# The second layer of a graph network in blocks of 1024 rows instead of 512

### What does this kernel compute?

```
# second layer, for each of two heads i (K = 2), on h = relu(layernorm(x)):
x_norm = _ln(h, g1, b1)
hh = x_norm @ ff0_w[i].T
s_src = hh @ attn_w[i, :c];  s_dst = hh @ attn_w[i, c:]
e = leaky_relu(s_src[:, None] + s_dst[None, :])
e = where(mask, e, NEG)
att = softmax(e, axis=1) @ hh + h
att = _ln(att, g2, b2)
h_next = h_next + elu(att @ ff1_w[i].T) / K
# x = x + h_next
```

### What was edited?

The second layer runs in 8 blocks of 1024 rows. Sixteen accumulators of 129 columns lie three to a bank in six banks, and each bank is copied out as soon as its last matmul is done. The weight instructions are 1024 rows wide; the ring still has four tiles, over the memory of the first layer's two rings. The row factors are made once for all rows, turned with two transposes, packed, stored, and broadcast to all partitions per block by a DMA. In the epilogue ScalarE scales, sums, squares and normalises, in 64 operations of 128 columns a block; VectorE keeps the residual, small ops and the ELU sum; GpSimd keeps one power and the loads.

```diff
-LAG1 = 2
+UNR1 = 4
+TPB1 = 8
...
+        ep_sb = sb("ep_sb", [P, (EBUF + PRING) * 2 * BLK])
+        p1 = ep_sb[:].rearrange("p (r k n) -> p r k n", r=PRING, k=K)
...
-        def acc1(k, t):
-            return acc[:, 2 * k + t // 2, (t % 2) * VW:(t % 2 + 1) * VW]
+        def acc1(i):
+            return acc[:, i // 3, (i % 3) * VW:(i % 3 + 1) * VW]
...
+            def load_mask1(b, q):
+
+                sp.dma_start_transpose(m_sb[:, ds(q % MBUF, 1)].rearrange("p m c n -> p (m c n)")
+                                       .rearrange("p (c n) -> p c n", n=BLK1),
+                                       mask_d[ds(b * BLK1, BLK1), ds(q * (UNR1 * P // 2), UNR1 * P // 2)])\
+                    .then_inc(mask_in, 16)
...
-                chain(pool.tensor_tensor(ta, oc[:, :, 0:D], bc(rl[:], KT), ALU.mult))
-                    pool.tensor_tensor(ta[:, k * TPB:(k + 1) * TPB], ta[:, k * TPB:(k + 1) * TPB], hb[:],
...
-                chain(pool.tensor_tensor(ta, ta, bc(es2[:, :, 0], KT), ALU.subtract))
-                pool.tensor_tensor(tb, ta, bc(erstd[:], KT), ALU.mult).then_inc(ln1_done, 1)
...
+            pool.wait_ge(w_packed, 1)
+            pool.dma_start(w_d, w_words).then_inc(w_out, 16)
+            pool.wait_ge(w_out, 16)
+            load_weights(0)
+            load_weights(1)
             stores_landed(NB)
-            with pool.Fori(0, NB - 1) as blk:
-                epilogue1(blk + 1, blk)
-            last1(NB, NB - 1)
+            pool.wait_ge(pv_done, S1)
+            load_h1(0)
+            load_x1(0)
+            for n in range(1, NB1 + 1):
+                if n + 1 < NB1:
+                    pool.wait_ge(p_made, S1 // 2 + n * NT)
+                    load_weights(n + 1)
+                if n < NB1:
+                    pool.wait_ge(att_done, n)
+                    load_h1(n)
+                pool.wait_ge(avar_done, n)
+                pool.tensor_tensor(arstd[:], avar[:], neg_half1[:], ALU.pow).then_inc(arstd_done, 1)
+                if n < NB1:
+                    pool.wait_ge(ob_done, 2 * n)
+                    load_x1(n)
...
+                act.activation(wnat[:, k, :], v1[:, :, K * VW + k], ACT.Exp, bias=bias1[:, 1, k:k + 1],
+                               scale=1.0 - SLOPE).then_inc(factors_done, 1)
...
+            def sums1(n):
+
+                for i in range(BANKS):
+                    if i < BANKS - 1:
+                        act.wait_ge(bank_done, (n - 1) * (BANKS - 1) + i + 1)
+                    else:
+                        act.wait_ge(pv_done, S1 + n * NT)
+                    lo, hi = 3 * i, min(3 * i + 3, KT)
+                    act.copy(oc1_flat[:, lo * VW:hi * VW], acc[:, i, 0:(hi - lo) * VW]).then_inc(sums1_out, 1)
+
+            def att_sums(n):
+
+                act.wait_ge(sums1_out, n * BANKS)
+                act.wait_ge(rl1_done, n)
+                for i in range(KT):
+                    act.activation(ta[:, i, :], oc1[:, i, 0:D], ACT.Copy, scale=rl1[:, i:i + 1])\
+                        .then_inc(scaled_done, 1)
+                act.wait_ge(att_done, n)
+                for i in range(KT):
+                    act.activation(junk[:, i, :], ta[:, i, :], ACT.Copy, accum_out=asum[:, i:i + 1])\
+                        .then_inc(asum_done, 1)
+                act.wait_ge(asum_done, n * KT)
+                act.activation(amean[:], asum[:], ACT.Copy, scale=-1.0 / D).then_inc(amean_done, 1)
+                act.wait_ge(amean_done, n)
+                for i in range(KT):
+                    act.activation(junk[:, i, :], ta[:, i, :], ACT.Square, bias=amean[:, i:i + 1],
+                                   accum_out=asq[:, i:i + 1]).then_inc(asq_done, 1)
+
+            def att_norm(n):
+                act.wait_ge(ashift_done, n)
+                for i in range(KT):
+                    act.activation(ta[:, i, :], ta[:, i, :], ACT.Identity, bias=ashift[:, i:i + 1],
+                                   scale=arstd[:, i:i + 1]).then_inc(ln1_done, 1)
                 for k in range(K):
-                    normalised(lnT[:, k, :], aux[:, k, :], 2).then_inc(attT_done, 1)
-                act.wait_ge(ymin_done, n)
-                act.activation(yexp, ymin, ACT.Exp).then_inc(yexp_done, 1)
-                act.wait_ge(ob_done, n)
-                act.dma_start(out_t[:, ds((n - 1) * (TPB // 2), TPB // 2), :], two(ob)).then_inc(out_stored, 16)
-                wait_here(act, out_stored, n * 16)
-
-            w_block(0)
-            act.wait_ge(factors_done, 2 * K)
+                    act.wait_ge(attT_psum, (n - 1) * K + k + 1)
+                    normalised(lnT[:, k, :], aux[:, :, :].rearrange("p b n -> p (b n)"), 2).then_inc(attT_done, 1)
+
+            def elu_exp(n):
+                for i in range(2):
+                    m = 2 * (n - 1) + i + 1
+                    act.wait_ge(y_mm, m)
+                    act.activation(yexp.rearrange("p t k d -> p (t k d)"), aux[:, :, :].rearrange("p b n -> p (b n)"),
+                                   ACT.Relu, scale=-1.0).then_inc(yneg_done, 1)
+                    act.wait_ge(yneg_done, m)
+                    act.activation(yexp, yexp, ACT.Exp, scale=-1.0).then_inc(yexp_done, 1)
+                    act.wait_ge(ob_done, m)
+                    row = (n - 1) * BLK1 + i * HALF * P
+                    act.dma_start(out[row:row + HALF * P, :].rearrange("(t p) d -> p t d", p=P), ob[i])\
+                        .then_inc(out_stored[i], 16)
...
+            def pack_w():
+
+                dve.wait_ge(w_T, 1)
+                dve.tensor_scalar(w_half[:, 1], w_T_psum, WTOP, DOWN, ALU.min, ALU.mult).then_inc(w_hi, 1)
+                dve.wait_ge(w_hi, 1)
+                dve.scalar_tensor_tensor(out=w_half[:, 0], in0=w_T_psum, scalar=WTOP, in1=w_half[:, 1],
+                                         op0=ALU.min, op1=ALU.subtract).then_inc(w_packed, 1)
...
             def turn1(b, q):
-                for u in range(UNR):
-                    jt = q * UNR + u
+                for u in range(UNR1):
+                    jt = q * UNR1 + u
                     s = b * NT + jt + S1
                     if u == 0:
-                        dve.wait_ge(mask_in, (NB * NQ + b * NQ + q + 1) * 16)
+                        dve.wait_ge(mask_in, (NB * NQ + b * NQ1 + q + 1) * 16)
                     dve.wait_ge(pv_done, s - PRING + 1)
                     for k in range(K):
                         ins = dve.scalar_tensor_tensor(
-                            out=p_sb[:, u % PRING, k, :], in0=w_pair[:, k, :],
+                            out=p1[:, u, k, :], in0=w_pair[b % 2][:, k, :],
                             scalar=c_pair[:, k, ds(jt, 1)], in1=mask_at(q, u), op0=ALU.max, op1=ALU.mult)
                     ins.then_inc(p_made, 1)
...
+            def add_rows(n):
+
+                dve.wait_ge(scaled_done, n * KT)
+                dve.wait_ge(h1_back, n * 16)
+                both = ta.rearrange("p (k t) d -> p k (t d)", k=K)
+                rows = hb1.rearrange("p (o t) d -> p o (t d)", o=1).to_broadcast([P, K, BLK1])
+                dve.tensor_tensor(both, both, rows, ALU.add).then_inc(att_done, 1)
+
+            def deviations1(n):
+
+                dve.wait_ge(asq_done, n * KT)
+                dve.tensor_scalar(avar[:], asq[:], 1.0 / D, LN_EPS, ALU.mult, ALU.add).then_inc(avar_done, 1)
+            def shifts1(n):
+
+                dve.wait_ge(arstd_done, n)
+                dve.tensor_tensor(ashift[:], amean[:], arstd[:], ALU.mult).then_inc(ashift_done, 1)
+
+            def elu_half(n, i):
+
+                m = 2 * (n - 1) + i + 1
+                dve.wait_ge(yexp_done, m)
+                flat = yexp.rearrange("p t k d -> p (t k d)")
+                dve.scalar_tensor_tensor(out=flat, in0=aux[:, :, :].rearrange("p b n -> p (b n)"), scalar=0.0, in1=flat,
                                          op0=ALU.max, op1=ALU.add).then_inc(elu_done, 1)
-                dve.wait_ge(elu_done, n)
-                dve.tensor_tensor(esum, elu[:, :, 0, :], elu[:, :, 1, :], ALU.add).then_inc(esum_done, 1)
-                dve.wait_ge(esum_done, n)
-                dve.wait_ge(xm_done, n)
-                dve.scalar_tensor_tensor(out=ob, in0=esum, scalar=1.0 / K, in1=xb[:], op0=ALU.mult,
-                                         op1=ALU.add).then_inc(ob_done, 1)
+                dve.wait_ge(elu_done, m)
+                dve.scalar_tensor_tensor(out=esum, in0=yexp[:, :, 0, :], scalar=-float(K), in1=yexp[:, :, 1, :],
+                                         op0=ALU.add, op1=ALU.add).then_inc(esum_done, 1)
+                dve.wait_ge(esum_done, m)
+                dve.wait_ge(x1_back, n * 16)
+                if n > 1:
+                    dve.wait_ge(out_stored[i], (n - 1) * 16)
+                dve.scalar_tensor_tensor(out=ob[i], in0=esum, scalar=1.0 / K, in1=xb1[:, i * HALF:(i + 1) * HALF, :],
+                                         op0=ALU.mult, op1=ALU.add).then_inc(ob_done, 1)
+
```

(173 more changed lines are left out.)

202 lines of the change are left out of this document (64 added, 138 removed).

### Where does the old version spend its time?

The page is one execution under the profiler, slowest core; times in us unless marked ns, Lnnn a source line. Parts: engine busy times, 40 slices in busy tenths (PEclk is TensorE's granted clock), DMA queues, the critical chain, the costliest instruction groups (busy, mean ns, idle before and its releaser), DMA issues.

```text
span 3247.3 us, 96445 instructions
## 1 busy us (share of the span) xinstructions
PE 2952.4 (91%) x40715; PEld 2523.1 (78%) x40715; DVE 3021.4 (93%) x4100; ACT 1340.1 (41%) x1564; POOL 728.7 (22%) x611
## 2 busy tenths in 40 slices
PE   3999999999999999999589888998889988999887
PEld 3766667776666677676589888998889888998887
DVE  5899999999999999999799999999999999999997
ACT  6777777777777777777520000000000000000000
POOL 7033332223333322222001122011210112111220
PEclk9999999999999999999899999999999999999998
DMA  8777777788778777773122222222222222222220
GB/s 135 99 90 106 99 101 97 99 98 105 101 104 104 100 102 94 101 102 63 46 52 50 53 57 57 63 50 47 59 61 57 55 49 57 63 57 42 62 50 21
DMA packets 597706, 244.39 MB, mean 75 GB/s; under 512 B 545664, under 2 KB 558464, under 8 KB 597376
## 3 DMA queue, kind: packets, MB, share of 16 engines
q0 software_dynamic: 39424, 83.96, 23.5%
q1 hardware_dynamic: 538496, 138.71, 21.9%
q10 hardware_dynamic: 19456, 16.79, 2.0%
HBM read 293.87 MB, written 79.77 MB: 115 GB/s over the span
## 4 chain that ended last, share of the span: by engine, by line
DVE 49%; PE 39%; issue 4%; DMA 3%; ACT 2%; POOL 2%; SPq 0%; POOLq 0%; DVEq 0%; ACTq 0%
DVE p_sb L929 32%; PE acc L1071 13%; PE acc L1053 12%; PE acc L1039 11%; DVE p_sb L798 6%; DVE e_sb L808 6%; DMA m_sb<-mask_scratch 2%; DMA mask_scratch<-in_adj_dram 1%; DVE es L757 1%; ACT e_sb L626 1%; PE aux L1137 1%; PE aux L1120 1%; DVE v_raw L953 1%; DVE es L760 1%; DVE v L918 1%
## 5 line engine op out<-in xcount | busy, mean ns | idle before, releaser
L1071 PE MATMUL acc<-v,p_sb 128*128 128x129 f16 (+1 forms) x24576 | 1446.6, 220 | 169.9 <-DVE p_sb L929 168.2
L1071 PEld LDWEIGHTS acc<-v,p_sb 128*128 128x128 f16 x24576 | 1424.4, 114 | 190.4 <-DVE p_sb L929 179.9
L929 DVE SCALAR_TENSOR_TENSOR p_sb<-v_raw,xT_hi,m_sb 128x512 f32<-128x512 f32 x2048 | 1479.4, 797 | 21.6 <-PE acc L1071 21.0
L1053 PEld LDWEIGHTS acc<-v_raw,p_sb 128*128 128x128 f16 x12288 | 737.6, 98 | 192.9 <-issue 62.0
L1053 PE MATMUL acc<-v_raw,p_sb 128*128 128x129 f16 (+1 forms) x12288 | 794.1, 220 | 39.3 <-DVE p_sb L798 38.9
L808 DVE TENSOR_TENSOR e_sb<-e_sb,m_sb 128x1024 f32<-128x1024 f32 x512 | 672.1, 1313 | 128.1 <-ACT e_sb L626 125.7
L626 ACT ACTIVATE e_sb<-acc,beta_n,beta_s 128x1024 f32<-128x1024 f32 x512 | 617.1, 1205 | 251.6 <-PE acc L1039 223.3
L798 DVE TENSOR_TENSOR p_sb<-e_sb,p_sb 128x1024 f16<-128x1024 f32 x512 | 661.7, 1292 | 0.0
L634 ACT CAST p_sb<-e_sb 128x1024 f16<-128x1024 f32 x512 | 530.6, 1036 | 73.0 <-DVE e_sb L808 68.0
L1039 PE MATMUL acc<-xT_hi,xT_lo 128*128 128x512 f16 x1024 | 388.2, 379 | 0.0
L1039 PE MATMUL acc<-xT_lo,xT_hi 128*128 128x512 f16 x1024 | 388.1, 379 | 0.0
(11 more groups left out here) (133 smaller groups left out, 1250.3 us busy)
## 6 DMA issues: line engine op xcount, KB each, us to landing
mask_scratch<-in_adj_dram POOLq DMA_DIRECT2D x64, 1024.0 KB, 15.3
v_raw<-src_scratch ACTq DMA_DIRECT2D x16, 512.0 KB, 4.4
v<-in_x_dram SPq DMA_DIRECT2D x8, 512.0 KB, 6.3
m_sb<-mask_scratch SPq DMA_TRANSPOSE x256, 4.2
xb<-in_x_dram ACTq DMA_DIRECT2D x16, 256.0 KB, 7.6
x_scratch<-xb POOLq DMA_DIRECT2D x16, 256.0 KB, 2.7
h_scratch<-hb POOLq DMA_DIRECT2D x16, 256.0 KB, 3.5
xb<-x_scratch POOLq DMA_DIRECT2D x16, 256.0 KB, 3.4
```

What stands on the lines that cost most here:

```text
L929: ins = dve.scalar_tensor_tensor(out=p_sb[:, u % PRING, k, :], in0=w_pair[:, k, :], scalar=c_pair[:, k, ds(jt, 1)], in1=mask_at(q, u), op0 ...
L1053: ins = pe.matmul(acc0(t), tile_columns(p_16[:, r, wh, s * BLK:(s + 1) * BLK], t), v0[:, ds((q * UNR + u) * (2 * VP) + vh * VP, VW)], star ...
L1071: ins = pe.matmul(acc1(k, t), p_half[:, u % PRING, k, :, 1 - wh] .rearrange("p (c n s) -> p c s n", c=TPB // 2, s=2)[:, t // 2, t % 2, :], ...
```

### How fast was the old version?

| what | value |
|---|---|
| time, median of 3 runs | 3249.7 us (3249.44 to 3250.44) |
| the profiled execution: time, span | 3249.32 us, 3247.3 us |
| TensorE matmul busy | 2952.4 us (91%) |
| VectorE busy | 3021.4 us (93%) |
| ScalarE busy | 1340.1 us (41%) |
| GpSimd busy | 728.7 us (22%) |
| mean granted TensorE clock | 0.991 |
| line 929 (weights of the second layer) on VectorE | 2048 instructions, 1479.4 us |
| line 1071 (their matmuls) on TensorE | 24576 matmuls, 1446.6 us |

### What was predicted before the run?

VectorE was taken to bound the second layer, with TensorE the bound after: its stage falls from 1,639 to 1,485 us, gaining 154; the end gives back 24, net -130, so 3,120 us (3,095 to 3,165).

### Did it help?

The kernel now needs 4.8% less time.

The time fell from 3249.89 us (3249.44 to 3250.44) to 3093.11 us (3092.65 to 3094.16), medians of four runs each: a ratio of 0.9518, interval 0.9501 to 0.9534, 157 us less. The profiled execution took 3094.16 us, its span is 3092.3 us.

A forecast was written before the change was run, and what follows sets the result against it.

The forecast's parts named there:

- the sum of TensorE's stage: Second layer's matmuls, first to last: floor 1,425 us plus fp32 matmuls, block ends, clock and lead, 1,485 us instead of 1,639.
- The pace of the matmuls: Second layer on TensorE: 58.0 ns each with weights ready, so 24,576 matmuls have a floor of 1,425 us.
- The seven epilogues' fp32 matmuls: Epilogues inside the second layer's stage: 336 fp32 matmuls at 0.125 us add 42 us on TensorE.
- 17 us set aside without a row: TensorE's stage: seven block ends add about 1 us each, low clock at the start and lost lead some 10.
- VectorE's need: Second layer: 1,024 weight instructions at 1.313 us, 1,345 us; with the remaining work some 1,425 us, under TensorE's 1,485.
- The end behind the last of these matmuls: After the second layer's last matmul: 1,024 rows in one chain, about 50 us instead of 26, 24 more.
- The start changes by a few us: Between the two layers: the start changes by a few us at most.
- large operations leave too: Second layer's epilogue: GpSimd's large operations leave as well; no size was given.
- The way to a slower kernel: Weight instructions at 1.64 us for 1024 columns: VectorE needs 1,755 us, time about 3,390 us; chance of slower 0.08.

### Why was the prediction right in its direction and too high in its time?

The main cause of the measured outcome: the second layer was bound by VectorE, and is now bound by TensorE, which runs without a hole at its own pace. The stretch from the first to the last of its matmuls fell from 1638.7 to 1450.5 us, 188 us; the longer end gave 29 back, and the later start 4.

What freed VectorE was measured piece by piece: with GpSimd's epilogue operations cut to one column in the old kernel, and nothing else changed, the time was 3142.68 us, 106 less; from there to the new kernel with its weight instructions halved to 512 columns, that is with all else of the change (the epilogue, the packing, the banks, which no run takes apart), it was 3104.60 us, 38 less (71 in the stage, less the longer end and start); the double width brought the last 11.5. These shares hold in this order: each piece takes off what VectorE still lacks against TensorE, and the last one finds little left. Width took as much off VectorE as GpSimd did, 111 us against 110. Most of the width's share is slack now, time in which VectorE waits, and it is worth something as such: with GpSimd operations of the old size added back to the new kernel in one row in each block, the wide kernel took 3148.97 us and the one with halved weight instructions 3201.29; with the same operations spread over the block, the wide one took 3093.50, no more than without them.

Point by point:

- The forecast was 3,120 us (3,095 to 3,165); 3093.11 were measured. That VectorE was the bound and TensorE would become it was right. The chain that ended last has TensorE at 75%, and TensorE's line idles for VectorE no more.
- The step that failed is the sum of TensorE's stage from its first matmul of the second layer to its last: the prediction made it 1,485 us, and it measured 1450.5. Three of its terms were too large. The pace of the matmuls, taken as 58.0 ns from one group of 384 in 22.27 us, is 57.37 ns over 2,304 in a row, 24,576 x 0.63 ns = 15 us less. Some 10 of the 15 are a misreading: the length of a short group holds the last matmul's own length as well, and from that group's start to the next group's the old kernel took 22.11 us, 57.6 ns each. The other 5 are a slightly quicker pace in the new kernel, whose cause no run shows. The seven epilogues' fp32 matmuls, priced at 42 us, took 7 x (2 x 0.88 + 2 x 1.84) = 38. And of 17 us set aside without a row for block ends, the low clock and lost lead, some 2 are left: at the block ends, where the banks are copied out one by one, no hole shows, TensorE waits for VectorE nowhere, and only the first matmuls are slow (187 in 13.24 us, at a granted clock of 0.50 up to 1590 us). These 35 us, less some 9 of end and start, are why the time fell below the range's low end.
- VectorE's need was put at 1,345 us for the weights, from 1.313 us of another instruction; they took 1257.7. That did not change the forecast time, since VectorE was not the bound of the sum.
- The end behind the last of these matmuls was put at 50 us and took 54.9, from 26: the 64 ScalarE operations took 22.1 us rather than 19, since the 32 with a bias per row (16 squares with a sum, 16 that also have a scale per row) go at 0.39 us and not 0.30. The rest of the 50 was not split into terms, so where the other 2 us lie stays open. The low granted clock there (0.50 to 0.66) is no difference between the kernels: sixteen matmuls with the second matrix took 3.79 us there, and 3.78 in the old kernel's end.
- "The start changes by a few us" was right: 4.3 us later. VectorE waited 2.7 us for the broadcast factors.
- GpSimd got half a sentence ("large operations leave too") and no number, though it was the largest piece in the order above: 7.1 us a block stood in the trace, in six weight instructions a block that ran beside a large GpSimd operation and show 1.1 to 2.4 us, against 0.74 for the others. It was missing from the reasoning and not from the sum, which priced VectorE's new need afresh. The forecast leaned on it unawares: with operations of that size back in one row in each block the new kernel took 3148.97 us, 56 more.
- The way to a slower kernel that the prediction named, wide weight instructions at 1.64 us, did not come: they go at 1.203 us.

The Trainium skill, "SBUF — State Buffer", section "Who interferes with whom", says: "A DVE instruction with two SBUF inputs contends with a GpSimd instruction that reads SBUF". The weight instruction reads factors and mask from SBUF, and these traces agree as far as the cost goes: 106 us came back when only GpSimd's operands shrank, and all 90 weight instructions above 0.9 us had overlapped a large GpSimd operation. What the two engines share is not told apart by any run here.

### What carries over to other kernels?

An engine that bounds nothing can still set the pace of the one that does: before an epilogue is put on GpSimd because it is idle, compare the length of VectorE's instructions beside it and away from it. When several savings fall on one engine, only the sum up to the next bound counts, and what remains is slack; slack counts within the lead of the ring and not over the whole block. Read a pace from a long row of instructions, since in a short one the last one's latency goes into it.

### What did the runs show of the hardware?

- Who pays in such a collision depends on how the operations stand. Added to the new kernel in one row in each block, 84 row products, 28 adds and 14 operations with a constant (128x512 each) kept GpSimd busy 240.4 us and cost VectorE 91 us; spread over the block, the same kept it busy 306.8 us and cost VectorE 60. With them spread, GpSimd's small power operation (128x16) took 8.97 us in the mean, and 2.92 us without them.
- VectorE's weight instruction costs 0.668 us at 512 columns and 1.203 at 1024; on a straight line that is an estimate of 0.13 us whatever its width and some 1.04 ns a column. The Trainium skill, "VectorE: DVE Perf Modes", section on the TRN2 errata, says that operations with a source in SBUF run slower than specified by a fixed cost per instruction and not by a constant factor. These two times fit a fixed part for each instruction; how much of it is that cost no run here shows.
- A sum read out of ScalarE shows as an instruction of its own of 187 ns, which overlaps its neighbours: sixteen copies of 128 columns with a sum each took 4.79 us, and sixteen with a factor per row and no sum 4.78. That does not make the sum free, for a copy with a factor per row shows 0.388 us in the mean and one with a sum 0.295; no run has the same copy with and without a sum.
